# Seams between the stages of an image-token kernel: order of low parts, units by image half, smaller last groups, and a two-tile entry into the feed-forward stage

### What does this kernel compute?

```python
gray = einsum('bchw,c->bhw', x, w)
edges = conv3x3(gray, scharr)                # two output maps, padding SAME
h = abs(edges).sum(axis=1) / 2               # (16, 256, 256)

z  = layernorm(h)                            # along the last axis
xn = layernorm(z) * gamma + beta
K  = real(C' @ exp(Lambda * pos))            # (256 taps, 256 channels), 64 complex modes
h  = h + causal_conv(xn, K) + D * xn         # along the 256 tokens of an image

y    = layernorm(h)
q(y) = round(y * 127 / max|y|) * max|y| / 127
h    = h + bitlinear(silu(bitlinear(q(y), w_gate)) * bitlinear(q(y), w_up), w_down)   # ternary weights
```

### Which lines change?

1. GpSimd runs the low gray parts of units 0 and 1 ahead of all mode pieces, and then two mode pieces after each further low part until the 13 are done. ScalarE instead of SyncE issues the 13 small loads, and the loads that patch the seam rows.
2. Units 0 to 7 are the first image half of all images and units 8 to 15 the second (before, the halves alternated).
3. The token groups are 4, 4, 4, 2 and 2 units instead of four times 4. The last unit's normalised tokens and their low part go to VectorE.
4. The first three state products are issued in the tail of the first stage and wait only for the low parts of the first half (`s_zlo` 8); the first two slots for them lie in `img`.
5. The feed-forward stage is entered when two tiles are prepared instead of eight; the other six are prepared in pieces between products.

```diff
-    NUG = NU // UG
+    GROUPS = ((0, 4), (4, 8), (8, 12), (12, 14), (14, 16))
+    FIRST = 2
+    PIECES_0 = (20, 6, 6, 6, 6, 6, 5, 0)
...
+            def tokens_of(u):
+                return slice(2 * u, 2 * u + 2)
...
-                sp.dma_start(img_u[:, u % UG]..., view[u // 2, u % 2]).then_inc(s_img[u % UG], 16)
+                sp.dma_start(img_u[:, u % UG]..., view[u % (NU // 2), u // (NU // 2)]).then_inc(s_img[u % UG], 16)
...
             powers = modes()
-            for _ in islice(powers, 3):
-                pass
             low_gray(0)
             low_gray(1)
             for k in range(NU + 9):
                 if k + 2 < NU:
                     low_gray(k + 2)
                 if k < NU:
-                    for _ in islice(powers, 2 if k == 0 else 1):
+                    for _ in islice(powers, 2):
                         pass
-                if k >= 9:
+                if 9 <= k < NU + 8:
                     low_part(k - 9)
...
+            def patch(g):                                # on ScalarE's queue, at step b + 1
+                a, b = GROUPS[g]
+                s = a // (NU // 2)
+                act.wait_ge(s_h, b)
+                act.wait_ge(s_seamd, 16)
+                row, first = (P - 1) * (1 - s), 2 * a - B * s
+                act.dma_start(h[row:row + 1, 2 * a:2 * b, :], seam_rows[s:s + 1, first:first + 2 * (b - a), :]).then_inc(s_patch[g], 16)
...
+            load_small()                                 # ScalarE
             red(0)
-            red(1)
             band_high()
             high_gray(0)
+            red(1)
+            high_gray(1)
             red(2)
-            high_gray(1)
...
             def state(i):                                # TensorE
                 if i == 0:
                     pe.wait_ge(s_sw, 1)
-                    pe.wait_ge(s_h, NU)
+                    pe.wait_ge(s_abs, NU - 1)
+                    pe.wait_ge(s_zlo, NU // 2)
...
-            pe.wait_ge(s_zhi, UG * NUG)
-            pe.wait_ge(s_zlo, UG * NUG)
-            state(0)
+            for i in range(3):
+                state(i)
+            pe.wait_ge(s_zlo, NU - 1)
+            pe.wait_ge(s_zlod, 1)
             for g in range(NG):
                 near(g)
                 if g:
                     natural(g - 1)
-                if g % 2 == 0 and g + 2 < NG:
-                    state(g // 2 + 1)
+                if g % 2 == 0 and g // 2 + 3 < UB:
+                    state(g // 2 + 3)
...
+            def last_tokens():                           # VectorE
+                u, g = NU - 1, NG_A - 1
+                dve.wait_ge(s_nr, 15 * (g + 1))
+                dve.wait_ge(s_zlo, u - UG + 1)
+                for i in range(2):
+                    n = 2 * (u - GROUPS[g][0]) + i
+                    ins = V.tensor_scalar(z32[:, u % UG, i, :], h[:, 2 * u + i, :], nr[:, g % 2, 1, n:n + 1], nr[:, g % 2, 3, n:n + 1],
+                                          ALU.mult, ALU.add)
+                ins.then_inc(s_zd, 1)
+                dve.wait_ge(s_zhi, NU)
+                V.tensor_tensor(zlo[:, tokens_of(u), :], z32[:, u % UG], zhi[:, tokens_of(u), :], op=ALU.subtract).then_inc(s_zlod, 1)
...
-                g, c = divmod(k - 6, UG)
-                if 0 <= g < NUG:
-                    if c < 2:
-                        token_stats(g, c)
-                    if c == 1:
+                for g, (a, b) in enumerate(GROUPS):
+                    if k == b + 2:
+                        if g == NG_A - 1:
+                            state_products(0)
+                        token_stats(g, True)
+                    if k == b + 3:
+                        token_stats(g, False)
                         scales = token_scales(g)
...
+            last_tokens()
+            state_products(1)
+            state_products(2)
...
+            def prepare_first():
+                cols = slice(0, FIRST)
+                for i in range(FIRST):
+                    ins = V.bn_stats(fst[:, i, :], h[:, i, :])
+                ins.then_inc(s_fst0, 1)
+                yield from moments(0, cols, (s_fst0, 1), s_mom0)
+                yield from inverse_deviations(0, cols, s_std0)
+                largest(0, 0, s_cen0, 1, s_fam0)
+                yield
+                yield from group_scales(0, cols, (s_fam0, 1), s_fr0, s_xsc0)
...
-            norms = prepare(0)
-            for _ in norms:
+            for _ in prepare_first():
                 pass
             for r in range(NT // GT):
                 norms = prepare(r + 1) if r < NT // GT - 1 else iter(())
+                if r == 0:
+                    norms = chain(prepare(0), norms)
```

More of the change, by code:

```diff
@@ L2 @@
 from contextlib import ExitStack
-from itertools import islice
+from itertools import chain, islice
 import concourse.bass as bass
@@ L189, in build_vit_block @@
         s_seamd = sem("s_seamd")
-        s_patch = [sem(f"s_patch{i}") for i in range(S2 * NUG)]
+        s_patch = [sem(f"s_patch{i}") for i in range(NG_A)]
         s_band = sem("s_band")
@@ L227, in build_vit_block @@
         s_zlo = sem("s_zlo")
+        s_zd = sem("s_zd")
+        s_zlod = sem("s_zlod")
         s_hb = sem("s_hb")
@@ L249, in build_vit_block @@
         s_xsc = sem("s_xsc")
+        s_fst0 = sem("s_fst0")
+        s_mom0 = sem("s_mom0")
+        s_std0 = sem("s_std0")
+        s_cen0 = sem("s_cen0")
+        s_fam0 = sem("s_fam0")
+        s_fr0 = sem("s_fr0")
+        s_xsc0 = sem("s_xsc0")
         s_xq = sem("s_xq")
@@ L397, in _ @@
                     sp.dma_start(seam_rows.rearrange("s b w -> (s b) w"), he[:, 0, :]).then_inc(s_seamd, 16)
[L398 to L401, removed]
             load_weights(0)
-            for s in range(S2):
-                patch(2, s)
             sp.wait_ge(s_kpair, 1)
@@ L409, in _ @@
                 load_toeplitz(i)
-                if i == 1:
-                    for s in range(S2):
-                        patch(3, s)
             for i in (1, 2):
@@ L602, in centre @@
             def centre(r, i):
-                if i == 0:
+                first = r == 0 and i < FIRST
+                if first:
+                    pool.wait_ge(s_mom0, 4)
+                elif i == 0 or (r == 0 and i == FIRST):
                     pool.wait_ge(s_mom, 4 * (r + 1))
@@ L609, in centre @@
                 mean = fmv[:, i:i + 2].rearrange("p (i w) -> p i w", w=1).broadcast_to((P, 2, H))
-                pool.tensor_tensor(cen_slots(r, i, 2), h[:, n:n + 2, :], mean, op=ALU.subtract).then_inc(s_cen, 1)
+                pool.tensor_tensor(cen_slots(r, i, 2), h[:, n:n + 2, :], mean, op=ALU.subtract).then_inc(s_cen0 if first else s_cen, 1)
             def quantize(n):
@@ L667, in magnitudes, with token @@
                 nc.scalar.activation(maps[:, u % 2], psum[:, 2 * (u % 2):2 * (u % 2) + 2, :], ACT.Abs).then_inc(s_abs, 1)
[L669 to L681, removed]
+            def token(u):
+                g = [b > u for _, b in GROUPS].index(True)
+                a = GROUPS[g][0]
+                if u < NU - 1:
+                    act.wait_ge(s_nr, 15 * (g + 1))
+                    if u >= UG:
+                        act.wait_ge(s_zlo, u - UG + 1)
+                    for i in range(2):
+                        n = 2 * (u - a) + i
+                        ins = nc.scalar.activation(z32[:, u % UG, i, :], h[:, 2 * u + i, :], ACT.Identity, bias=nr[:, g % 2, 3, n:n + 1],
+                                                   scale=nr[:, g % 2, 1, n:n + 1])
+                    ins.then_inc(s_z, 1)
+                    act.wait_ge(s_z, u + 1)
+                else:
+                    act.wait_ge(s_zd, 1)
+                nc.scalar.activation(zhi[:, tokens_of(u), :], z32[:, u % UG], ACT.Copy).then_inc(s_zhi, 1)
             def weight_sum(i):
@@ L708, in _ @@
                     magnitudes(k - 1)
+                for g, (a, b) in enumerate(GROUPS):
+                    if k == b + 1:
+                        patch(g)
                 if k + 3 < NU:
@@ L744, in x_quantize @@
                 n = GT * r + c
-                if c % GT == 0:
+                first = not from_start(r, c, FIRST)
+                if first and c == 0:
+                    act.wait_ge(s_xsc0, 1)
+                elif c % GT == 0 or (c == FIRST and not from_start(r, c, FIRST + 1)):
                     act.wait_ge(s_xsc, r + c // GT + 1)
@@ L1169, in edge_sum, with token_stats @@
                 dve.wait_ge(s_abs, u + 1)
-                t = B * (u % 2) + 2 * (u // 2)
-                V.tensor_tensor(h[:, t:t + 2, :].rearrange("p b w -> p (b w)"), maps[:, u % 2, 0], maps[:, u % 2, 1],
+                V.tensor_tensor(h[:, tokens_of(u), :].rearrange("p b w -> p (b w)"), maps[:, u % 2, 0], maps[:, u % 2, 1],
                                 op=ALU.add).then_inc(s_h, 1)
[L1174 to L1177, removed]
+            def token_stats(g, first):
+                a, b = GROUPS[g]
+                half = b - a
+                if first:
```

(78 more changed lines are left out.)

59 lines of the change are left out of this document (26 added, 33 removed).

### What did one profiled run look like?

One profiled execution on the slowest core, in us unless ns is written; L12 is line 12 of the kernel. 1 busy time (PEld: TensorE's weight loads), 2 busy tenths in 40 slices (PEclk: granted clock), 3 DMA queues, 4 the chain that ended last, 5 costly groups with the idle time before them and its releaser, 6 DMA issues.

```text
span 351.4 us, 6187 instructions
## 1 busy us (share of the span) xinstructions
PE 243.3 (69%) x2104; PEld 147.3 (42%) x2104; DVE 268.2 (76%) x552; ACT 198.5 (56%) x294; POOL 227.8 (65%) x352
## 2 busy tenths in 40 slices
PE   0008996896974009969879812887797698779983
PEld 0003442343431006848667600344454364446662
DVE  5360999789989706774957397799999999999890
ACT  2220546273755791156451711585997599759973
POOL 4188888884533694996755730177579557957775
PEclk9999999898998558989999975799999999999999
DMA  7892118562008997988930000000100100001102
GB/s 179 225 334 89 54 42 264 186 197 102 3 10 186 222 249 220 219 156 165 220 69 3 3 0 0 0 2 30 33 30 31 45 33 31 30 30 45 43 32 76
DMA packets 39034, 34.12 MB, mean 97 GB/s; under 512 B 3288, under 2 KB 38520, under 8 KB 39008
## 3 DMA queue, kind: packets, MB, share of 16 engines
q1 hardware_dynamic: 39008, 33.80, 37.4%
HBM read 29.31 MB, written 4.49 MB: 96 GB/s over the span
## 4 chain that ended last, share of the span: by engine, by line
DVE 47%; PE 20%; POOL 17%; issue 6%; ACT 5%; SPq 3%; DMA 2%; POOLq 0%; DVEq 0%; ACTq 0%
DVE z L1327 8%; DVE ptm L1332 7%; PE psum L963 5%; PE psum L912 5%; POOL F L448 4%; POOL mixed L550 3%; POOL zlo L556 3%; DVE fst L1268 2%; DVE fam L1288 2%; DVE img L1063 2%; PE psum L984 2%; POOL F L451 2%; DVE h L1171 2%; DMA d_b<-in_L_attn_D_dram 2%; PE psum L824 2%
## 5 line engine op out<-in xcount | busy, mean ns | idle before, releaser
L824 PE MATMUL psum<-mixed,bparts 128*128 128x512 f16 x288 | 67.7, 396 | 32.3 <-POOL mixed L550 32.3
L616 POOL TENSOR_SCALAR pq<-z,ptm 128x1024 f16<-128x1024 f32 x32 | 35.8, 1119 | 41.4 <-DVE ptm L1339 40.9
L824 PEld LDWEIGHTS psum<-mixed,bparts 128*128 128x128 f16 x288 | 28.7, 101 | 69.9 <-issue 33.7
L963 PE MATMUL psum<-wuT,mixed 128*128 128x512 bf16 x128 | 34.0, 389 | 17.1 <-DVE z L1327 17.1
L1327 DVE TENSOR_TENSOR z<-psum,raw 128x1024 f32<-128x1024 f32 x32 | 39.1, 1221 | 6.4 <-PE psum L963 3.9
L1332 DVE TENSOR_REDUCE ptm<-z 128x1 f32<-128x1024 f32 x32 | 38.9, 1216 | 0.8
L765 ACT ACTIVATE raw<-psum,gsc 128x1024 f32<-128x1024 f32 x32 | 35.6, 1114 | 3.7 <-PE psum L963 3.7
L984 PE MATMUL psum<-wdT,mixed 128*128 128x256 bf16 x256 | 33.2, 273 | 3.3 <-ACT mixed L773 3.3
L963 PE MATMUL psum<-wgT,mixed 128*128 128x512 bf16 x128 | 34.4, 393 | 1.5 <-ACT mixed L757 1.5
L595 POOL TENSOR_TENSOR h<-h,bias 128x256 f32<-128x256 f32 x32 | 35.2, 1149 | 0.0
L773 ACT ACTIVATE mixed<-psum 128x1024 bf16<-128x1024 f16 x32 | 32.8, 1024 | 0.0
(11 more groups left out here) (194 smaller groups left out, 600.2 us busy)
## 6 DMA issues: line engine op xcount, KB each, us to landing
img<-in_x_dram SPq DMA_DIRECT2D x16, 768.0 KB, 6.0
toe<-filters SPq DMA_DIRECT2D x14, 512.0 KB, 6.0
out_dram<-h SPq DMA_DIRECT2D x32, 128.0 KB, 1.7
toe<-filters SPq DMA_DIRECT2D x14, 256.0 KB, 7.1
raw<-in_L_ffn_w_gate_dram SPq DMA_DIRECT2D x1, 1024.0 KB, 7.0
gray_b<-filters SPq DMA_DIRECT2D x2, 512.0 KB, 7.8
img<-in_L_ffn_w_up_dram SPq DMA_DIRECT2D x1, 1024.0 KB, 11.6
img<-in_L_ffn_w_down_dram SPq DMA_DIRECT2D x1, 1024.0 KB, 12.7
```

Of the source, the lines that this page charges most:

```text
L616: pool.tensor_scalar(pq[:, n % 2, :], prod[:, n % 2, :], ptm[:, n % 4, 2:3], HMAGIC, op0=ALU.mult, op1=ALU.add).then_inc(s_pq, 1)
L824: last = T.matmul(dst, bparts[:, bp, 3 * o + dx, :], gparts[:, u % PS, gp, :, dx:dx + H], start=(dx + i == 0), stop=(dx + i == 4))
L963: last = T.matmul(bank[b0 + j], xT[:, c % 2, k, :], w[:, k, HI * j:HI * j + HI], start=(k == 0), stop=(k == KC - 1))
```

### How long did it take before?

| | before |
|---|---|
| time, median of 3 runs | 354.77 us |
| the profiled execution: time | 353.28 us |
| the profiled execution: span | 351.4 us |
| VectorE busy | 268.2 us (76%) |
| TensorE matmuls busy | 243.3 us (69%) |
| GpSimd busy | 227.8 us (65%) |
| ScalarE busy | 198.5 us (56%) |
| chain that ended last | VectorE 47%, TensorE 20%, GpSimd 17% |

### What happened to the run time?

New time over old: 1.0343, so slower.

After the change the kernel takes 364.83 us (median of 4 runs, 363.48 to 365.26), against 353.51 us before (median of 4, 351.44 to 355.78). The ratio on record is 1.0343, 95% interval 1.0288 to 1.0397 (the two medians alone give 1.032). It is slower by 3.4%, where 339 us was forecast. An execution over 1.5% above the fastest of its kernel counts as slow: ratios and intervals are of the others, the medians further down are of all executions, and where two or three of four are slow no interval is given. The profiled execution has a span of 362.8 us against 351.4 us.

The account below looks back on a forecast made before the run. GpSimd, working without a pause, was taken to bound the first stage's modes, and VectorE the feed-forward stage. From 354.8 us, 1 lost at the front and 12 (tail), 2 (convolution), 3 (entry) won gave 338.8, said as 339 us, range 330 to 348.

Parts of the forecast that it names:

- the three seams: First-stage start, last edge sum to first state product, and feed-forward entry: 1 us lost, 12 us won, 3 us won.
- the front: First-stage start: TensorE starts near 14 instead of 28.02 us; between 4 us won and 4 lost, taken as 1 lost.
- the entry: First feed-forward statistics to first product: 17.9 us becomes about 12, some 3 us come back, 3 us won.
- the tail: Last edge sum to first state product: 20.9 us becomes near 11; with state products ahead, 12 us won.
- the forecast of 16 us won: Whole kernel: 354.8 us, plus 1 in the front, minus 12, 2 and 3 elsewhere, gives 338.8 us.
- two units fewer: First stage: when the modes end, near 73 us, two units fewer are through; the early start gains almost nothing.
- the term of 12 us: Tail: patch, statistics, chain and tokens near 11 us instead of 20.9, state products another 2 us; 12 us won.
- 2 us more for the state products ahead: Tail: state products issued ahead take another 2 us off the start of the convolution, within the 12 us won.
- 2 us from three state products fewer: Convolution: three state products fewer among its groups give perhaps 2 us.
- 14 us won: Tail and convolution together: 12 us won in the tail and perhaps 2 us in the convolution.
- some 3 us of these 6 would come back: Feed-forward entry: the other six tiles' work stands between products of a VectorE that limits the stage.
- The way to slower that I had named: First stage: modes delay filter taps and Toeplitz loads over 15 us, convolution waits, about 363 us; slower by over 2%: 0.03.

### Why was the prediction wrong?

**What made the kernel slower.** Two of the three seams, the front and the entry, cost time, and the third, the tail, gave nothing. GpSimd's new order (two low parts first, then two mode pieces after each low part) and the entry into the feed-forward stage with two tiles cost 5.7 and 4.6 us: with the first stage's front put back alone the kernel took 359.15 us, with the entry put back alone 360.23 us, and with both 353.93 us, the time before the change (ratio 1.0026, 0.9984 to 1.0067). The tail on its own was not put back. By the spans of the two traces the forecast of 16 us won and the 11.4 us lost lie 27.4 us apart: 15.9 us of that in the tail, 5.9 us in the front, 7.1 us in the entry, and the convolution did 1.5 us better than forecast. Within the front it is the order: put back alone it gave 360.97 us, while the small loads put back alone gave 366.41 us in the same set of runs.

**The front: right mechanism, wrong size.** I had said that GpSimd works without a pause, that the early start of TensorE would therefore be worth almost nothing, and that two units fewer would be through when the modes end; I entered 1 us lost. The first stage's last edge sum came 6.9 us later. The step that failed was to enter those two units at no price. VectorE's step that turns the modes into filter taps (step 10) waits for the modes and for the edge sum of unit 9. Before the change the two met within half a microsecond (77.5 and 77.9 us), so the old order was balanced there. After it the modes were ready at 76.1 us and the edge sum at 83.6 us. To finish the modes 1.4 us sooner was useless, and the low parts of units 6 to 9, 4 to 8 us later, went straight onto the path. Unit 9's edge sum was 5.7 us late. What was added after it lies in the last two units' matmuls, 10.6 us from the first to the last instead of 8.0, at a mean granted clock of 0.75, so partly at the lower of its two levels (1.2 and 2.4 GHz). Of five other kernels with the new order, each the one after the change with one other edit, two took 8.0 us for these matmuls and three 9.3 to 10.5 us; their last edge sums were at 115.4 to 118.1 us, so about 5 us of the 6.9 do not hang on these matmuls.

**The tail: the term of 12 us was wrong, and it is the largest miss.** I had added up patch load, statistics, one chain and one token pair, about 11 us behind the last edge sum instead of 20.9, and 2 us more for the state products ahead. From the last edge sum to the first Toeplitz group it took 27.5 us, against 23.6 before. The sum left out what stood in VectorE's queue ahead of the last group. Behind the last edge sum at 117.5 us VectorE still had the end of an earlier group's chain, the whole work of the first small group (121.2 to 127.6 us) and a state product, so the last group's statistics began only at 128.8 us: 11.3 us that I had entered with 3 us for the patch load. A group of two units needs the same series of 18 small VectorE operations (I had counted 16) as one of four; in the one trace with one last group of four the tail took 27.6 us, the same. The last chain took 7.3 us where I had counted 3.5: seven of its operations took 0.7 to 1.1 us instead of 0.16 us, while GpSimd was busy with a memset and four low parts. And the state products, which I had counted as a gain ahead of the path, came onto it: TensorE's third state waited for VectorE, so the first Toeplitz group began 3.9 us after its last input. In the kernel before, with one state product there, it began 2.8 us after it; with two states ahead, 0.1 us.

**The convolution.** I had expected 2 us from three state products fewer in it, and it became 3.5 us shorter, so tail and convolution together changed by 0.4 us where I had counted 14 us won. That the state products are the reason is not shown: three rounding operations of VectorE in this stage took 11.1 us before and 6.8 us after, and without any change to this stage its length lay between 65.0 and 68.0 us in the other kernels of the experiments, with three states ahead as well. In the kernel with two states ahead the convolution took 7.9 us longer and gave the tail's gain back, 6.2 us of it in the same three operations.

**The entry: the gain came in part, and more came back than I had counted.** I had said 17.9 us would become about 12 and some 3 us of these 6 would come back. The first product came 13.9 us after the first statistics, a gain of 4.0 us; but from the first to the eighth product it took 35.8 us instead of 27.8, so 8.0 us came back. I had counted VectorE's moved work and left out ScalarE's queue: the quantisation of tile 2, which needs the scales of the other six tiles, stands ahead of the activation of tile 1 and waited 7.75 us for them, so VectorE's second product came 7.6 us after its first instead of 3.8. That is about half of the 8.0 us (I had counted 3 us in all); most of the rest, 3.7 us, lies between the second and the fifth product, where VectorE now has the preparation of the next round that it began right behind the first product before, and was not split further. The Trainium skill, page "PSUM — Partial Sum Buffer", section "Engine vs sequencer instructions", says that the queues of ScalarE, VectorE and GpSimd are strictly first in, first out; the trace agrees: the activation of tile 1 starts right behind the quantisation of tile 2 (231.55 and 231.14 us), though its own input had been there since 224.6 us.

**The way to slower that I had named** (modes so late that taps and Toeplitz loads come over 15 us later) did not happen: the modes came sooner, and the first Toeplitz load was issued 4.6 us later (110.99 instead of 106.41 us). I had put 0.03 on slower by over 2%.

### What carries over to other kernels?

On an engine that is never idle, a new order only moves waits (TensorE waited 31.5 us for low parts after the change and 32.3 us before): look for the later point where its two products meet, and see whether they meet together there already. Price a move by the engine whose queue it enters: an operation put ahead of its inputs, on ScalarE (a scale 7.75 us away) or TensorE (a bank 3.9 us away), holds up everything behind it. When work is cut into smaller groups, count the serial chain of each group, which does not shrink with the group.

### What did the runs show of the hardware?

Small VectorE operations can last as long as the GpSimd instruction beside them. In the kernel after the change, timeline of VectorE in the last chain:

```profile
130.35 0.16 DVE L311 TENSOR_TENSOR nr<-st 128x4 f32<-128x4 f32 x1
...
131.63 1.00 DVE L316 SCALAR_TENSOR_TENSOR nr<-nr 128x4 f32<-128x4 f32 x1
132.67 1.08 DVE L320 TENSOR_SCALAR nri<-nr 128x4 int32<-128x4 int32 x1
133.79 1.07 DVE L323 TENSOR_TENSOR nr<-nri 128x4 f32<-128x4 f32 x1
134.89 1.07 DVE L324 SCALAR_TENSOR_TENSOR nr<-nr 128x4 f32<-128x4 f32 x1
```

and of GpSimd:

```profile
131.44 4.51 POOL L537 TENSOR_TENSOR zlo<-z,zhi 128x512 f16<-128x512 f32 x4
```

The four low parts end at 132.62, 133.73, 134.84 and 135.95 us, and the four VectorE operations at 132.64, 133.75, 134.86 and 135.97 us, each some 0.02 us behind one of them. So the cost is not a fixed factor: these operations, 0.16 us long by themselves, ended when the GpSimd instruction did. Beside GpSimd's memsets it depended on the form: a tensor-scalar operation from 130.54 us ended with the memset (131.39 and 131.36 us), while the tensor-tensor and scalar-tensor-tensor operations between 126.2 and 127.6 us took 0.16 us beside two other memsets. Large operations vary too. Timeline of the kernel before:

```profile
168.57 5.74 DVE L1063 TENSOR_SCALAR img<-img,winv 128x2048 f32<-128x2048 f32 x1
168.81 4.41 POOL L595 TENSOR_TENSOR h<-h,bias 128x256 f32<-128x256 f32 x4
...
188.87 1.29 DVE L1063 TENSOR_SCALAR img<-img,winv 128x2048 f32<-128x2048 f32 x1
```

One form of operation took 5.7 us with GpSimd adding the bias beside it and 1.3 us where the last bias addition ended 0.1 us after it began. The Trainium skill, page "GPSIMD Engine Reference", section "1. Specifications", says that GpSimd shares its SBUF interfaces with VectorE and contends with VectorE instructions that have two SBUF inputs or run in a two-port mode; the trace agrees in kind beside the low parts, with 0.16 against 1.07 us for one shape of tensor-tensor operation. The three rounding operations took 6.8 us in sum after the change and 13.0 us with two states ahead, with the same code; that the moment at which the two engines meet makes this difference is my reading, and no run isolated it or its share of the convolution's time.
